# Sixteen unused matmuls on TensorE before the first GIN layer of a GNN and mixture-of-experts kernel

## The diff under test

A call of an existing helper is added to TensorE's program between the last aggregation step of tile 0 and the transpose of the biases. It issues sixteen float32 128x128 matmuls of the identity with itself into `acc`, a PSUM bank that nothing holds a value in at that point, and waits for no semaphore and signals none.

```diff
             aggregate(0, 5)
             aggregate(0, 6)
             aggregate(0, 7)
+            keep_busy(16)
             biases_in_columns()
             gin1(0, 0)
             gin1(0, 1)
```

## The program it belongs to

```python
def _L0_gnn_ref(x, adj, eps, W1, b1, W2, b2):
    aggregated = jnp.einsum('bnm,bmd->bnd', adj, x)
    h = (1.0 + eps) * x + aggregated
    h = jax.nn.relu(h @ W1 + b1)
    return h @ W2 + b2
...
    rh = jax.nn.relu(features @ router_w1 + router_b1)
    expert_logits = jax.nn.softmax(rh @ router_w2 + router_b2, axis=-1)
    top_w, top_i = jax.lax.top_k(expert_logits, TOP_K)
    routing_weights = jax.nn.softmax(top_w, axis=-1)
    h1 = jax.nn.relu(jnp.einsum('bsd,edh->bseh', features, expert_w1) + expert_b1)
    h2 = jax.nn.relu(jnp.einsum('bseh,ehf->bsef', h1, expert_w2) + expert_b2)
    expert_out = jnp.einsum('bsef,efo->bseo', h2, expert_w3) + expert_b3
    sel = jnp.take_along_axis(expert_out, top_i[:, :, :, None], axis=2)
    combined = jnp.sum(sel * routing_weights[..., None], axis=2)
    return combined
...
x = x + _L0_gnn_ref(_layernorm(x, axis=-1), adj, ...)
x = x + _L0_ffn_ref(_layernorm(x, axis=-1), ...)
return x
```

## Where the time went without the edit

| | |
|---|---|
| median of 3 runs | 444.09 us (443.94 to 447.23) |
| profiled execution: own time | 444.97 us |
| profiled execution: span | 443.2 us |
| mean granted TensorE clock | 0.979 |
| TensorE busy, matmul | 420.5 us, 95% |
| TensorE busy, weight load | 365.0 us, 82% |
| VectorE busy | 349.3 us, 79% |
| ScalarE busy | 319.2 us, 72% |
| GpSimd busy | 308.5 us, 70% |
| `e_sb` load, issue to landing | 16.9 us |

### One profiled run, no edit

The page is one execution under the profiler, slowest core; times in us unless marked ns, Lnnn a source line. Parts: engine busy times, 40 slices in busy tenths (PEclk is TensorE's granted clock), DMA queues, the critical chain, the costliest instruction groups (busy, mean ns, idle before and its releaser), DMA issues.

```text
span 443.2 us, 8031 instructions
## 1 busy us (share of the span) xinstructions
PE 420.5 (95%) x2482; PEld 365.0 (82%) x2482; DVE 349.3 (79%) x1026; ACT 319.2 (72%) x751; POOL 308.5 (70%) x266
## 2 busy tenths in 40 slices
PE   5767979999999999999999999999999999999996
PEld 5656647888888889888888889888888889887886
DVE  5556968989797988889797888898896987656743
ACT  0147977697969789697969789697969786666551
POOL 2137996996997969796997969696987957512221
PEclk9959988999999999999999999999999999999999
DMA  6998969948867596958767686959776342031461
GB/s 212 268 252 177 205 128 230 198 169 184 218 144 179 174 174 186 208 179 186 217 137 159 204 174 183 215 174 211 199 154 148 115 105 93 31 144 37 136 184 39
DMA packets 76199, 74.57 MB, mean 168 GB/s; under 512 B 9544, under 2 KB 69724, under 8 KB 76156
## 3 DMA queue, kind: packets, MB, share of 16 engines
q1 hardware_dynamic: 70674, 69.85, 64.5%
q10 hardware_dynamic: 5482, 4.21, 3.8%
HBM read 69.25 MB, written 4.78 MB: 167 GB/s over the span
## 4 chain that ended last, share of the span: by engine, by line
PE 82%; DMA 5%; SPq 4%; POOL 4%; ACT 2%; DVE 1%; issue 1%; DVEq 0%; ACTq 0%
PE bank L1142 18%; PE bank L1035 17%; PE bank L1037 17%; PE bank L1036 17%; PE bank L1082 6%; DMA e_sb<-L_ffn_expert_w 4%; PE bank L1105 3%; POOL adj_lo L460 2%; SPq L258 2%; PE bank L1089 2%; PE bank L1151 1%; PE bank L1051 1%; DMA gate_all<-gate_rows 1%; SPq L263 1%; POOL h1e_lo L467 1%
## 5 line engine op out<-in xcount | busy, mean ns | idle before, releaser
L460 POOL TENSOR_TENSOR adj_lo<-adjT,adj_hi 128x512 fp32r<-128x512 f32 x112 | 144.4, 1301 | 13.2 <-ACT adj_hi L828 13.1
L467 POOL TENSOR_TENSOR h1e_lo<-h1e,h1e_hi 128x512 fp32r<-128x512 f32 x48 | 66.0, 1375 | 78.8 <-ACT h1e L938 78.8
L1142 PE MATMUL bank<-e_sb,h2e 128*128 128x128 f32 x768 | 99.4, 276 | 0.0
L937 ACT ACTIVATE h1e_hi<-bank,bias_cols 128x512 fp32r<-128x512 f32 x96 | 65.7, 684 | 45.2 <-PE bank L1037 44.8
L1142 PEld LDWEIGHTS bank<-e_sb,h2e 128*128 128x128 f32 x768 | 94.3, 192 | 3.1
L655 DVE SCALAR_TENSOR_TENSOR h2e<-bank,neg_eb,gate_all 128x512 f32<-128x512 f32 x96 | 70.5, 736 | 19.2 <-DMA gate_all<-gate_rows 14.7
L575 DVE STREAM_TRANSPOSE adjT<-raw 128x512 f32<-128x512 f32 x112 | 73.7, 684 | 3.3 <-POOL adj_lo L460 3.3
L828 ACT ACTIVATE adj_hi<-adjT 128x512 fp32r<-128x512 f32 x112 | 68.3, 628 | 0.0
L938 ACT ACTIVATE h1e<-bank,bias_cols 128x512 f32<-128x512 f32 x96 | 65.5, 683 | 0.0
L1035 PE MATMUL bank<-adj_hi,xn_lo 128*128 128x512 f32 x112 | 47.6, 425 | 3.3 <-POOL adj_lo L460 3.2
L1037 PE MATMUL bank<-adj_hi,xn_hi 128*128 128x512 f32 x112 | 44.9, 401 | 0.0
(11 more groups left out here) (119 smaller groups left out, 810.9 us busy)
## 6 DMA issues: line engine op xcount, KB each, us to landing
raw<-adj SPq DMA_DIRECT2D x54, 512.0 KB, 9.1
gate_all<-gate_rows SPq DMA_DIRECT2D x48, 512.0 KB, 5.4
x<-x SPq DMA_DIRECT2D x16, 256.0 KB, 2.8
y_out<-y SPq DMA_DIRECT2D x16, 256.0 KB, 5.7
x_perm<-x SPq DMA_DIRECT2D x60, 64.0 KB, 3.9
raw<-adj ACTq DMA_DIRECT2D x8, 128.0 KB, 5.1
raw<-adj SPq DMA_DIRECT2D x8, 128.0 KB, 5.6
raw<-adj ACTq DMA_DIRECT2D x4, 256.0 KB, 8.2
```

What stands on the lines that cost most here:

```text
L460: nc.gpsimd.tensor_tensor(adj_lo[:, n % SLOTS, :], adjT[:, n % RING, :], adj_hi[:, n % SLOTS, :].bitcast(F32), ALU.subtract).then_inc(s_ad ...
L467: nc.gpsimd.tensor_tensor(h1e_lo[:, e % 2, :], h1e[:, e % 2, :], h1e_hi[:, e % 2, :].bitcast(F32), ALU.subtract).then_inc(s_h1lo["pool"], 1)
L937: nc.scalar.activation(h1e_hi[:, e % 2, :], z1[e % 2][:, :], ACT.Relu, bias=eb1_col[:, e:e + 1])
L1142: last = mm(acc[:, n], h2e[:, e % 2, n], e3_sb[:, e, :], start=(e == 0 and k == 0), stop=False, skip_group_check=True)
```

## A guess before measuring

TensorE was taken to wait for single arrivals in the first 45 us, e_sb landing at 35.08 us regardless. Starting time plus slow stretch minus later gap: 444.1 + 2.4 - 0.5 = 446.0 us, range 443.5 to 448.0.

## Measured

Run time went up by 0.71%.

| | before | changed |
|---|---|---|
| median | 446.61 us (442.86 to 450.21, 20 runs) | 448.72 us (445.52 to 453.28, 20 runs) |
| ratio | | 1.0071, 95% interval 1.0044 to 1.0099 |
| span of the profiled execution | 443.2 us | 446.2 us |
| mean granted TensorE clock of it | 0.979 | 0.983 |

The change made the kernel slower by about 3 us: the 0.7% by which the ratio lies above 1 is 3.2 us of 444 us, and the spans differ by 3.0 us. The ratio leaves out slow executions, more than 1.5% above the fastest of their kernel (three before, one changed), and the medians in the table, which differ by 2.1 us, keep them. The mean granted clock rose a little all the same. The kernel before, run 20 times, has a median of 446.61 us; the first three runs gave 444.09 us.

What follows compares the result with a forecast made beforehand.

Steps and rivals of the forecast that it cites:

- the starting value of 444.1 us: First term of the forecast sum: the time of the kernel before, to which 2.4 us of loss was added.
- the slow stretch: Bias sums and aggregation after the e_sb wait at a lowered clock until 39 to 42 us, costing 1.5 to 3.2 us.
- the 0.5 us that a later gap was to give back: Last term of the sum: a shifted later gap may return up to 1 us, entered as 0.5 us.
- The addition fits into the wait for hT_lo: After the first tile's sum: 32 added records take 3.7 us, 19.7 to 23.4 us, inside a 5.00 us wait.
- The clock stays up, and GIN 2 takes 1.9 us instead of 3.7: First tile's GIN layers: only 1.3 us idle remains, so the clock stays at 2.4 GHz and GIN 2 shortens.
- Nothing is won: Before the bias sums: TensorE's next work needs e_sb, landing at 35.08 us regardless; its wait grows from 1.14 to 4.2 us.
- the two savings named: First tile's GIN layers: GIN 1 ends about 1.4 us earlier, and GIN 2 takes about 1.9 us instead of 3.7.
- The longer wait lowers the clock for the work behind it: At the e_sb wait: a 4.2 us gap should make the clock fall again, near 33 to 35.5 us.
- No loss, if that gap leaves the clock up or the fall is short: At the e_sb gap: the strongest way to no loss, with the time ending at 443.9 us.
- Most of the delay is carried to the end: After the aggregation: GpSimd had 0.24 us of slack and TensorE later waits for it, so most delay persists.

Runs made afterwards that it cites:

- run 20: Not a label but part of "run 20 times": the unchanged kernel before, measured in 20 runs, median 446.61 us.

## Looking back

### Why the prediction named the right mechanism and missed the time

The prediction was 446.0 us, 1.9 us above the 444.1 us of the first three runs, with a range of 443.5 to 448.0. Measured were 448.72 us, above the range, and a ratio of 1.0071 (1.0044 to 1.0099), about 3 us of loss. The direction and the way of the loss were right. Three terms of the sum were not: the starting value of 444.1 us was 2.5 us under the median of 20 runs, the slow stretch cost 3.3 us and not 2.4, and the 0.5 us that a later gap was to give back did not come. The first alone decides the range: the measured 3 us on top of 444.1 would be 447.1 us, inside it, and the forecast 1.9 us on top of 446.61 would be 448.5 us, outside it.

**Main cause.** The added matmuls keep TensorE's clock at 2.4 GHz for the first tile's GIN layers, which saves nothing, since the next work waits for the load of the third expert weights. That wait grows from 1.14 to 4.01 us, the clock falls to 1.2 GHz as it ends, near 34.8 us, and the bias sums and the aggregation behind it, which lie in the chain of work that ended last in both profiles, take 2.70 and 7.55 us instead of 1.50 and 5.43. That is 3.3 us more. The load landed 0.4 us earlier, and 2.96 us of delay remain at the transposes that follow. Two kernels that differ by fourteen unused matmuls in that wait show the cause: with the wait open the clock was 0.79 from 35 to 43 us and the aggregation took 7.11 us, with it filled 1.00 and 5.43 us, and the medians were 447.94 and 444.95 us (the means, 447.27 and 445.42 us, differ by less).

Point by point:

- *The addition fits into the wait for hT_lo, an input of GIN 1, and delays nothing.* Right: 32 records took 3.74 us (3.7 forecast), and the wait shrank from 5.00 to 1.35 us.
- *The clock stays up, and GIN 2 takes 1.9 us instead of 3.7.* Right for the changed kernel: 2.02 us at a granted clock of 1.00. It hangs on how late hT_lo comes: in another kernel with the same sixteen matmuls there, 1.94 us of idle time was left, and the clock fell behind it.
- *Nothing is won, as e_sb, the third expert weights, lands when it lands.* Right: the next work started at 34.72 us, before the change at 35.08. The work ahead of the wait was forecast to end at 30.9 us and ended at 30.71; the two savings named, 1.4 and 1.8 us, taken from 33.94 give that 30.7, so 30.9 was a small slip in the sum.
- *The longer wait lowers the clock for the work behind it, near 33 to 35.5 us.* Right: it fell near 34.8 us and was 0.50 from 35 to 41 us. In the kernel before, the clock fell near 21.8 us, 2.1 us after work had stopped ahead of GIN 1; here it fell 4.1 us after work had stopped. With 22 unused matmuls ahead of GIN 1, where this wait was 3.12 us, it fell 5.0 us after, when TensorE had been at work again for 1.9 us. So the fall did not keep one distance from the start of the idle time.
- *No loss, if that gap leaves the clock up or the fall is short.* It did not happen: the slow stretch lasted from 34.8 to 41.6 us.
- *The slow stretch costs 1.5 to 3.2 us, taken as 2.4.* This term was mis-sized: it cost 3.3 us in the changed kernel's trace, just outside its bounds, 1.2 us in the twelve bias-sum records and 2.1 us in the aggregation. The stretch was expected to last until 39 to 42 us and was priced near the middle; it lasted until 41.6 us, close to the late end.
- *The later gap gives 0.5 us back.* This step failed, and no measurement stood behind its size. The later gap was as long as before (2.06 against 2.07 us), the clock fell behind it again, and both traces have 0.94 as the mean over 60 us from about its end. The gap moved with the delay, and nothing was gained. In the two profiles of other kernels in which the clock did not fall there, the time from the transposes to the end was only 0.5 and 0.7 us shorter, so there was little to give back.
- *Most of the delay is carried to the end.* Right, and the sum should have had all of it. From the start of the transposes to the end of the span it was 401.5 us before and 401.5 us after; over eight profiles of seven kernels it was 400.8 to 402.4 us while that start moved between 40.7 and 45.0 us. Behind the transposes the chain of work that ended last passes through ScalarE and GpSimd, and nothing on it took the delay up. GpSimd had 0.24 us of slack before the change and waited 3.23 us after it.
- *The starting point, 444.1 us.* Three runs, the median of which lay low in the spread: 20 runs of the kernel before gave 446.61 us (442.86 to 450.21). The range around 446.0 was too narrow for a starting value known from three runs that spread over 3.3 us.

The spread of the kernel before itself goes with the clock. In the 23 runs of it that stood beside the two kernels with fourteen matmuls more or less, those with a mean granted clock of 0.983 or more have a median of 444.1 us (9 runs), and those at 0.977 or less one of 448.4 us (10 runs); in 35 other runs the two medians are 443.8 us (11 runs) and 446.9 us (6 runs). This is an association in the records; what sets the clock of one execution was not tested.

The Trainium skill, "TensorE: Matmul & The Clock Gate", section "HAM oscillation — how this bites in real kernels", describes a kernel in which a wait for DMA between bursts of matmuls throttles TensorE, so that the next burst starts slow. By that, this trace agrees: 4.01 us of waiting for a load, then 0.50 of the clock. The same page, section "What's actually happening", says of the clock gate that "the default state is throttled, and activity releases the throttle". The pair of kernels with fourteen matmuls more or less agrees too, as more activity gave 1.00 in place of 0.79.

### What to carry to other kernels

Before TensorE is kept warm through one wait, ask what the work behind it waits for next: if that is a load, the time saved becomes idle time there, and the clock can fall where the work is on the path. Unused matmuls are worth pricing over the whole chain of waits, up to the first wait that does not depend on TensorE; here, once the first wait was filled, the second had to be filled as well to lose nothing, and even then nothing was won against the kernel before (ratio 0.9995, 0.9954 to 1.0035). In the profile of that kernel the chain of work that ended last ran from 60.86 to 74.83 us through a load of an adjacency block, where in the kernel before it ran through GpSimd and TensorE: TensorE's clock was no longer what held this stretch. Take the starting time from as many runs as its spread asks for: three runs that lie 3.3 us apart do not fix a baseline for a change of 2 us.

### What the runs showed that was not expected

- Whether a short gap lowers the clock differs between executions. All eight profiles have a wait of 2.04 to 2.09 us near 60 to 65 us, in which TensorE waits for GpSimd. Behind it the clock fell to 0.50 in six, as in the kernel before (2.07 us until 61.21 us, 0.50 from 63 us), and stayed at 1.00 in two, one with sixteen unused matmuls in each earlier gap (2.04 us until 63.78 us) and one with 22 and 14 (2.04 us until 60.23 us). The second of these had a mean clock of 1.0 and the shortest span, 441.5 us. What decides between the two outcomes was not tested.
- Matmuls with one moving column also feel the clock: twelve records took 1.40 to 1.50 us at full clock and 2.70 us at 0.50.
- The load of `e_sb` took 16.6 to 19.8 us in the eight profiles and landed between 33.3 and 36.8 us; in the five in which TensorE waited for it, it ended the wait between 34.55 and 35.08 us. A fixed number of unused matmuls can't fill such a gap exactly in every execution: sixteen ran 1.0 and 2.3 us past the load in the two profiles that had them there.
